# A vision tower on one core: the first half of the tokens goes ahead into the recurrence

### Which function is being tuned?

```python
h = _L0_tok_ref(x, L0_tok_W)                       # patches (576 x 768) @ W (768 x 256)
h = h + _L0_attn_ref(_layernorm(h, axis=-1), ...)  # the recurrent block
...
# _L0_attn_ref, for each direction, four layers:
z = sigmoid(h @ Wz + bz);  h_tilde = tanh(h @ Wh + bh)
h_new = linear_scan(clip(1 - z), z * h_tilde)      # along the 36 tokens of an image
if i > 0: h_new = h_new + h
h = layernorm(h_new) * gamma + beta
...
out = concat(h_fwd, h_bwd) @ fusion_W + fusion_b
```

### Which lines change?

Half 0 is embedded first and its LayerNorm runs among the embedding products of half 1. The recurrence begins as soon as half 0 is normalised; half 1's LayerNorm runs among the products of steps 0 and 1, which need half 0 alone. To that end:

- the loads of `xp` are split by halves: four pairs (k = 0, 1, 2 to 3, 4 to 5) of weights and half 0, then half 1 in two DMAs; `wf` is loaded behind layer 1's weights instead of layer 0's;
- the zeros of the fill products are written first on GpSimd, and TensorE begins with 12 fill products before the first load has landed; the fills inside the first LayerNorm (8 and 10) are gone;
- `shift_bias` moves from the first LayerNorm to the drain, in the place of 4 fill products, into bank 7, and waits there for `ln_center` of step 14 (`s_cen`); `fbias` is made just before `add_fused`;
- ScalarE scales the fusion weights in step 2, between sigmoid and tanh, into a buffer of their own (`wfs`, cut from the unused end of `arena`).

```diff
+FIRST_ROWS = (slice(0, 1), slice(1, 2), slice(2, 4), slice(4, 6))
...
-            for k in range(KF):
-                sp.dma_start(wt[:, k, :], w_tok[k * P:(k + 1) * P, :]).then_inc(s_in[k], 16)
-                sp.dma_start(xp[:, k, :], patches[k * P:(k + 1) * P, :]).then_inc(s_in[k], 16)
+            for g, ks in enumerate(FIRST_ROWS):
+                sp.dma_start(wt[:, ks, :], w_rows[:, ks, :]).then_inc(s_in[g], 16)
+                sp.dma_start(xp[:, ks, half(0)], x_rows[:, ks, half(0)]).then_inc(s_in[g], 16)
+            for g in range(2):
+                ks = slice(3 * g, 3 * g + 3)
+                sp.dma_start(xp[:, ks, half(1)], x_rows[:, ks, half(1)]).then_inc(s_in[len(FIRST_ROWS) + g], 16)
...
-                if l == 0:
+                if l == 1:
                     sp.dma_start(wf[:], w_fus.rearrange("(k p) n -> p k n", p=P)).then_inc(s_load["wf"], 16)
...
+            pool.memset(zero16[:], 0.0).then_inc(s_const, 1)
             pool.memset(ident[:], 0.0).then_inc(s_const, 1)
...
-            for i in range(2):
-                power(LN_IN + i)
+            power(LN_IN)
...
+                if it == 1:
+                    power(LN_IN + 1)
...
+            pe.wait_ge(s_const, 1)
+            stay_warm(12)
+            for g, ks in enumerate(FIRST_ROWS):
+                pe.wait_ge(s_in[g], 32)
+                for k in range(ks.start, ks.stop):
+                    embed(0, k)
+            pe.wait_ge(s_in[4], 16)
+            embed(1, 0)
...
+            pe.wait_ge(s_h0, KH)
+            ln_mean(LN_IN, h[:, :, half(0)])
+            embed(1, 1)
+            embed(1, 2)
+            ln_square(LN_IN)
+            pe.wait_ge(s_in[5], 16)
+            embed(1, 3)
+            embed(1, 4)
+            ln_spread(LN_IN)
+            embed(1, 5)
...
             for it in range(STEPS):
                 products(it, 0)
-                if it >= 3:
+                if it == 0:
+                    pe.wait_ge(s_h0, 2 * KH)
+                    ln_mean(LN_IN + 1, h[:, :, half(1)])
+                elif it == 1:
+                    ln_spread(LN_IN + 1)
+                elif it >= 3:
                     ln_spread(LN_GRU + it - 3)
                 products(it, 1)
-                if it >= 2:
+                if it == 0:
+                    ln_square(LN_IN + 1)
+                elif it >= 2:
                     ln_square(LN_GRU + it - 2)
...
             ln_mean(LN_MOE - 1, yy[3])
-            stay_warm(4, 2)
+            pe.wait_ge(s_cen, LN_MOE - 1)
+            for m in range(KH):
+                shift_bias(m)
             ln_square(LN_MOE - 2)
...
+                if it == 0:
+                    squares(LN_IN + 1)
+                if it == 2:
+                    sc_.wait_ge(s_load["wf"], 16)
+                    for k in range(4):
+                        sc_.activation(wfs[:, k, :], wf[:, k, :], ACT.Identity,
+                                       scale=vec[:, V_GAM + k % 2:V_GAM + k % 2 + 1], bias=0.0).then_inc(s_wfs, 1)
...
+            take_tokens(0)
+            ln_center(LN_IN)
+            ln_eps(LN_IN)
+            ln_norm(LN_IN)
+            dve.wait_ge(s_load["vec"], 16)
+            dve.tensor_scalar(nbz[:], vec[:, V_BZ:V_BZ + 16], -1.0, None, ALU.mult).then_inc(s_vconst, 1)
+            take_tokens(1)
+            ln_center(LN_IN + 1)
...
+                if it == 1:
+                    ln_norm(LN_IN + 1)
...
+                if it == 0:
+                    ln_eps(LN_IN + 1)
```

More of the change, by code:

```diff
@@ L229, in tower @@
         token = [sb(f"token{i}", [TT, CT], mybir.dt.int32) for i in range(2)]
-        arena = sb("arena", [P, 8704], F32R)
+        arena = sb("arena", [P, 6400], F32R)
+        spare = sb("spare", [P, 2304])
+        wfs = spare[:, 0:4 * H].rearrange("p (k n) -> p k n", k=4)
         zero16 = sb("zero16", [P, NT], mybir.dt.bfloat16)
@@ L290, in _ @@
         def _(sp):
-            for k in range(KF):
-                sp.dma_start(wt[:, k, :], w_tok[k * P:(k + 1) * P, :]).then_inc(s_in[k], 16)
-                sp.dma_start(xp[:, k, :], patches[k * P:(k + 1) * P, :]).then_inc(s_in[k], 16)
+            w_rows, x_rows = [x.rearrange("(k p) n -> p k n", p=P) for x in (w_tok, patches)]
+            for g, ks in enumerate(FIRST_ROWS):
[4 more added lines that the diff above has]
+                sp.dma_start(xp[:, ks, half(1)], x_rows[:, ks, half(1)]).then_inc(s_in[len(FIRST_ROWS) + g], 16)
             sp.dma_start(vec[:], vecs).then_inc(s_load["vec"], 16)
@@ L372, in _ @@
             pool.memset(empty[:], 0.0).then_inc(s_empty, 1)
-            pool.memset(zero16[:], 0.0).then_inc(s_const, 1)
             pool.wait_ge(s_const, 7)
@@ L529, in shift_bias @@
                 for k in range(4):
-                    last = pe.matmul(bank[:, 3, m:m + 1], wf[:, k, m * P:(m + 1) * P], vec[:, V_BET + k % 2:V_BET + k % 2 + 1],
+                    last = pe.matmul(bank[:, 7, m:m + 1], wf[:, k, m * P:(m + 1) * P], vec[:, V_BET + k % 2:V_BET + k % 2 + 1],
                                      start=(k == 0), stop=(k == 3))
@@ L539, in ln_pair @@
                 ln_square(i)
[L540 to L543, removed]
+                stay_warm(4, 5)
                 pe.wait_ge(s_cen, i + 2)
                 ln_square(i + 1)
[L546 to L549, removed]
+                stay_warm(5, 5)
                 ln_spread(i)
@@ L552, in ln_pair, with embed @@
                 stay_warm(10, 4)
[L555 to L562, removed]
-            pe.wait_ge(s_const, 11)
-            pe.wait_ge(s_vconst, 7)
-            ln_pair(LN_IN, s_h0, 2)
+            def embed(n, k):
+                for m in range(KH):
+                    last = pe.matmul(bank[:, 2 * n + m, 0:NT], wt[:, k, m * P:(m + 1) * P],
+                                     xp[:, k, half(n)], start=(k == 0), stop=(k == KF - 1))
+                    if k == KF - 1:
+                        last.then_inc(s_tok, 1)
+            pe.wait_ge(s_const, 1)
[6 more added lines that the diff above has]
+            embed(1, 0)
+            pe.wait_ge(s_const, 11)
+            pe.wait_ge(s_vconst, 6)
+            pe.wait_ge(s_h0, KH)
[8 more added lines that the diff above has]
+            embed(1, 5)
             def fuse(n, k, rows=range(KH)):
@@ L573, in fuse @@
                 for m in rows:
-                    last = pe.matmul(bank[:, 2 * n + m, 0:NT], wf[:, k, m * P:(m + 1) * P],
+                    last = pe.matmul(bank[:, 2 * n + m, 0:NT], wfs[:, k, m * P:(m + 1) * P],
                                      yy[2 * n + k // 2][:, k % 2, :], start=(k == 0), stop=(k == 3))
@@ L587, in products @@
                         pe.wait_ge(s_load[f"wg{l}"], 16)
-                if s == 0 and g == 1:
-                    pe.wait_ge(s_norm, 2)
-                    pe.wait_ge(s_fb, 1)
                 if s >= 1:
@@ L971, in _ @@
             sc_.activation(awake[:], mean_h[0:1, :], ACT.Sigmoid)
-            for i in range(2):
-                squares(i)
+            squares(LN_IN)
             sc_.wait_ge(s_load["vec"], 16)
[L975 to L979, removed]
+            sc_.wait_ge(s_vconst, 7)
             for it in range(STEPS + 1):
@@ L1136, in _ @@
             dve.memset(asum[:], 0.0).then_inc(s_vconst, 1)
-            dve.wait_ge(s_load["vec"], 16)
-            dve.tensor_scalar(nbz[:], vec[:, V_BZ:V_BZ + 16], -1.0, None, ALU.mult).then_inc(s_vconst, 1)
             def out_var(i):
@@ L1193, in _, with take_tokens @@
                             cmask[:].rearrange("p (o t) -> p o t", o=1).broadcast_to([AT, 4, AT])).then_inc(s_vconst, 1)
-            for n in range(2):
+            def take_tokens(n):
                 for m in range(KH):
@@ L1198, in _ @@
                     dve.tensor_copy(h[:, m, half(n)], bank[:, 2 * n + m, 0:NT]).then_inc(s_h0, 1)
-            ln_pair(LN_IN)
-            dve.wait_ge(s_wb, KH)
-            dve.tensor_tensor(fbias[:], bank[:, 3, 0:KH], vec[:, V_FB:V_FB + KH], ALU.add).then_inc(s_fb, 1)
+            take_tokens(0)
[6 more added lines that the diff above has]
+            ln_center(LN_IN + 1)
             def candidate(s):
@@ L1264, in add_fused @@
                 last.then_inc(s_hf, 1)
+            dve.wait_ge(s_wb, KH)
+            dve.tensor_tensor(fbias[:], bank[:, 7, 0:KH], vec[:, V_FB:V_FB + KH], ALU.add).then_inc(s_fb, 1)
             dve.wait_ge(s_fb, 1)
```

### Where does the old version spend its time?

One profiled execution on the slowest core, in us unless ns is written; L12 is line 12 of the kernel. 1 busy time (PEld: TensorE's weight loads), 2 busy tenths in 40 slices (PEclk: granted clock), 3 DMA queues, 4 the chain that ended last, 5 costly groups with the idle time before them and its releaser, 6 DMA issues.

```text
span 439.3 us, 6649 instructions
## 1 busy us (share of the span) xinstructions
PE 409.6 (93%) x2593; PEld 344.6 (78%) x2593; DVE 204.9 (47%) x438; ACT 148.3 (34%) x321; POOL 103.1 (23%) x126
## 2 busy tenths in 40 slices
PE   6999999999999989998999999869999999898895
PEld 4787888888778979988989889847774487677784
DVE  0326688888846224243243332401207379624452
ACT  1124666666315112121121121100554224227642
POOL 2012555444312722021020220220100400002440
PEclk9989999999996999999999999979999999999989
DMA  7999990000000256857658560117000000000001
GB/s 252 352 298 298 393 354 7 1 1 0 2 0 1 81 143 241 265 139 238 207 133 298 153 188 10 19 25 246 0 1 0 0 1 4 2 0 0 1 1 54
DMA packets 30613, 48.45 MB, mean 110 GB/s; under 512 B 2160, under 2 KB 26864, under 8 KB 28528
## 3 DMA queue, kind: packets, MB, share of 16 engines
q1 hardware_dynamic: 28208, 45.17, 31.4%
q0 software_dynamic: 2368, 2.80, 4.2%
HBM read 38.90 MB, written 9.05 MB: 109 GB/s over the span
## 4 chain that ended last, share of the span: by engine, by line
PE 72%; DMA 8%; DVE 6%; issue 6%; ACT 4%; POOL 3%; SPq 1%; POOLq 0%
PE bank L596 13%; PE bank L713 11%; PE bank L730 9%; DMA wg<-slots 7%; PE bank L481 6%; PE bank L486 5%; PE bank L500 3%; PE bank L792 3%; PE bank L559 3%; PE bank L781 3%; PE bank L912 3%; PE bank L574 2%; PE bank L845 2%; POOL slots L433 2%; PE bank L521 1%
## 5 line engine op out<-in xcount | busy, mean ns | idle before, releaser
L713 PE MATMUL bank<-tt,wup 128*128 128x192 f32 x512 | 86.9, 327 | 0.7 <-ACT tt L1023 0.7
L713 PEld LDWEIGHTS bank<-tt,wup 128*128 128x128 f32 x512 | 83.1, 191 | 0.9 <-issue 0.9
L1331 DVE TENSOR_TENSOR scratch<-bank,scratch 128x192 f32<-128x192 f32 x64 | 22.8, 356 | 86.6 <-ACT scratch L1038 86.6
L596 PE MATMUL bank<-gru_x,wg 128*128 128x288 f32 x192 | 50.8, 408 | 0.0
L444 POOL DMA_INDIRECT mixed<-wg,token x16 | 22.6, 1412 | 115.0 <-DVE wg L1345 112.5
L481 PE MATMUL bank<-zero 128*128 128x288 bf16 (+1 forms) x266 | 44.5, 313 | 3.8 <-issue 3.8
L399 POOL TENSOR_TENSOR rm<-ve,half_neg 96x3 f32<-96x3 f32 x24 | 20.5, 856 | 116.0 <-DVE ve L1170 109.1
L1038 ACT ACTIVATE scratch<-bank 128x192 f32<-128x192 f32 x64 | 21.1, 330 | 70.7 <-PE bank L713 70.7
L596 PEld LDWEIGHTS bank<-gru_x,wg 128*128 128x128 f32 x192 | 35.6, 190 | 8.8
L481 PEld LDWEIGHTS bank<-zero 128*128 128x128 bf16 (+1 forms) x266 | 28.3, 110 | 12.3 <-issue 4.1
L416 POOL TENSOR_TENSOR sq<-sq 128x288 f32<-128x288 f32 x14 | 26.0, 1857 | 21.5 <-ACT sq L956 21.5
(11 more groups left out here) (217 smaller groups left out, 642.8 us busy)
## 6 DMA issues: line engine op xcount, KB each, us to landing
wup<-w_up SPq DMA_DIRECT2D x8, 2048.0 KB, 7.8
wdn<-w_down SPq DMA_DIRECT2D x8, 1024.0 KB, 6.3
slots<-empty SPq DMA_DIRECT2D x2, 2385.0 KB, 19.9
wg<-w_gru SPq DMA_DIRECT2D x4, 1024.0 KB, 11.4
wup<-w SPq DMA_DIRECT2D x2, 1024.0 KB, 8.9
xp<-patches SPq DMA_DIRECT2D x6, 288.0 KB, 5.3
wg<-slots SPq DMA_DIRECT2D x16, 99.4 KB, 5.3
xp<-w_qkv SPq DMA_DIRECT2D x1, 1536.0 KB, 16.2
```

The lines of the kernel that those rows point to most:

```text
L596: last = pe.matmul(bank[:, 2 * g + m, 0:NT], wg[:, l, d, g, k, m * P:(m + 1) * P], src, start=(k == 0), stop=(k == KH - 1))
L713: last = pe.matmul(bank[:, 2 + m % 4, g * 256:g * 256 + C], wup[i][:, k, g * I + m * P:g * I + (m + 1) * P], xg[i][:, k, :], start=(k == 0 ...
L1331: dve.tensor_tensor(gt[m % 2], bank[:, 2 + m % 4, 0:C], sg[m % 2], ALU.mult).then_inc(s_vact[c], 1)
```

### How fast was the old version?

| | |
|---|---|
| three runs, us | 440.14, 440.19, 440.54 |
| profiled execution, us | 441.06 |
| its span, first to last instruction, us | 439.3 |
| TensorE busy in it | 409.6 us, 93% |
| VectorE, ScalarE, GpSimd busy | 204.9, 148.3, 103.1 us |
| mean granted TensorE clock | 0.976 of full speed |
| start of the recurrence's products | 27.94 us |
| drain and fusion | about 116 to 130 us |

### Did it help?

Faster: a run takes 1.2% less time than it did.

The changed kernel takes **434.95 us** in the median of 4 runs (434.68 to 435.86). The kernel before, beside it, takes 440.16 (440.09 to 440.54). The ratio is 0.9882, 95% interval [0.9851, 0.9913], so it is faster by 5.2 us. The forecast was 436.6, from 433.4 to 439.0. The ratios leave out runs that are more than 1.5% above the fastest of the same kernel; this concerns two of experiment 8's nine runs alone, the profiled one among them.

What follows compares the result with a forecast made beforehand. TensorE was taken to bound the kernel without a hole from 4.18 us through step 1's products. Start -6.5, shift +1.3 and drain clock +1.6 make -3.6: 440.19 to 436.6 us, range 433.4 to 439.0.

Steps and rivals of the forecast that it cites:

- The start: From load to step 1's products: TensorE without holes, LayerNorm steps covered, products done at 29.65 instead of 36.18, 6.5 us earlier.
- The scaling: Fusion weights scaled on ScalarE in step 2: 1.71 us moved, tanh delayed about 0.7 under 1.22 of cover, costed at nothing.
- The shift's own price: In the drain, the shift's 16 records (1.78 us) replace four fills (0.49): +1.3 us.
- The clock in the drain: One-column work in the drain likely lowers the clock for 3.42 us, half of it lost: +1.6 us, bounds 0 and 3.2.
- the second rival: In the drain the low clock lasts 6.80 us instead of 3.42, giving 438.2 us; chance 0.13.
- The rival of a full clock: The clock stays full in the drain, so only the shift's +1.3 is paid there: 435.0 us; chance 0.28.
- The stretches behind the drain: Low clock at 134.60 and 291.60 may shift against the work; taken as nothing, bounds -1.6 and +0.8 us for both.
- The sum: Whole kernel: -6.5 + 1.3 + 1.6 = -3.6 us, from a median of 440.19 to 436.6; the forecast itself had chance 0.45.

Runs made afterwards that it cites:

- experiment 8: The changed kernel with the patches loaded as whole rows for both halves in each group, TensorE's order unchanged: 438.77 us, ratio 0.9943.
- second execution: Profiled execution of the changed kernel run once more with nothing altered, for comparison on one chip; its runs: 436.32 us, ratio 0.9906.
- experiment 3: The kernel before with its old start, the shift moved to the drain, fills in the shift's old place, scaling moved too: 440.7 us, ratio 1.002.
- experiment 4: The changed kernel without the 12 fill products at the very start: 436.52 us, ratio 0.9927.
- experiment 1: The changed kernel with the shift amid the second half's full-width fusion products and the 4 drain fills back: 433.38 us, ratio 0.9857.
- experiment 2: The changed kernel without the shift, so the output lacks beta's part of the fused bias, and the four fills back: 430.21 us, ratio 0.9806.
- experiment 6: The changed kernel with four full-width fills behind each half of the shift, at the shift's own place: 436.52 us, ratio 0.9926.
- experiment 7: The changed kernel with the shift moved into steps 6 and 8 of the recurrence and the four drain fills back: 433.81 us, ratio 0.985.
- second group: Later set of four kernels, including the unaltered changed kernel again (436.32 us), beside 19 runs of the kernel before (median 440.23 us).

### Why was the prediction right, and where not?

**The start: right.** -6.5 forecast, -6.14 and -6.45 measured. Half 0 is embedded at 11.8 and at 12.42 - 0.97 = 11.45 in the second execution, where the last pair has landed by 9.20 (forecast 11.4 and 9.5). The first product comes at 19.87 and 19.56 (about 19.5). Every LayerNorm step stood behind its cover, and the gain is still whole where the drain begins (110.61 against 116.75).

**The scaling: right at nothing.** The timeline of ScalarE after the change:

```profile
33.85 1.70 ACT L1016 ACTIVATE spare<-wf,vec 128x256 f32<-128x256 f32 x4
35.45 0.88 ACT L1025 ACTIVATE tt<-bank,vec 128x288 f32<-128x288 f32 x2
```

The tanh is done at 36.33, and the difference to before is the same -6.14 on both sides of it.

**The shift's own price: right**, 1.68 for 16 records less 0.49 for the fills, against +1.3.

**The clock in the drain: right in kind, mis-sized in the profiled execution.** The step was "In the earlier trace rows it lasted 3.42 us and in the earlier trace rows 6.80", from which came +1.6 with 3.2 as the upper bound. Measured were 3.41 us and +1.6 in one execution, 10.24 us and +4.9 in the other, beyond the bound. Experiments 3 and 4 had 6.83 us, the second rival's length, and experiment 8 again 10.24; from the last mean to the second `add_fused` they take 14.79, 14.79 and 16.44, which by the 11.53 of experiment 1 makes +3.3, +3.3 and +4.9. So nearly half of each stretch is lost, as the prediction had it; the length it took was the shortest of five. The rival of a full clock is out: with the shift in a row in the drain, all five traces fall there (115.75, 117.53, and 120.12, 116.73 and 120.20 in experiments 3, 4 and 8); without it, or with full-width records among it, all five stay at 1.00 (before, and experiments 1, 2, 6, 7). By the rule of the Trainium skill, page "TensorE: Matmul & The Clock Gate", section "What's actually happening", idleness brings the clock down. Experiment 8 agrees with it; the drain doesn't, since TensorE was busy for 3.10 of the 3.10 us ahead of the fall.

**The stretches behind the drain: the step that failed.** "I take nothing, with -1.6 and +0.8 as bounds" for the low clock in the routing and behind the experts. Behind the second `add_fused` the profiled execution gains 5.2, the second 7.10 - 3.54 = 3.6, of which the experts' rows are 0.8 in both. Part of it is the execution of before that they are held against, 0.87 above its median. Of the drain's fall the routing spares 3.41 us (from +0.07 to -1.49 in the table above). Behind it the ten traces show no tie to the drain: experiment 2, without a fall there, has the short stretches of the changed kernel behind the experts and at the end, and experiment 4, with one, has the long ones of the kernel before. So it is in the main luck that 4.9 lost and 5.2 gained meet in the profiled execution. What sets the lengths behind the routing stays open.

**The sum.** The medians moved by -5.2 in the first runs and by -3.9 in the second group. Less the start (about -6.3) and the shift (+1.2), about 0 and +1.2 are left for all that stands behind, each uncertain by some 1.3 (the interval of its ratio); the prediction had +1.6. Over all 12 runs of the changed kernel the median is 435.6, 1.0 below the forecast.

### What carries over to other kernels?

Where TensorE has no hole, work that the first step doesn't need is worth its own length at the start, and a step of another engine is hidden if independent products of that length stand between its producer and its consumer. A row of one-column records in the drain cost more than its length in all five traces that had it, by 1.6 to 4.9 us: put such records among full-width ones, as experiments 1 and 7 do. Where the clock falls and returns along a kernel, don't price one fall alone: compare several executions at the same mean clock, or the price of the fall is taken for that of the edit.

### What did the runs show of the hardware?

The same program falls to half clock at another microsecond, and for another time, in the two executions with a profile (115.75 for 10.24 us, and 117.53 for 3.41 us). Its time was 433.68 to 438.06 in 8 runs, and the three runs with the highest mean clock, 0.983, were the three fastest. A fall prevented at one place need not show in the total: with fills among the shift the drain kept 1.00, the routing had 6.83 us at 0.50 instead of 3.41, and the total was that of the changed kernel. A fall in the routing came in all ten traces. Why some falls last three times as long as others was not settled; in the 10.2 us at 0.50 TensorE was busy all the time, and from 123.24 on with full-width records alone.
